# Batch norm's scale in fewer steps, x first on one queue, two weight tiles requested together, side work of ScalarE later

## The diff under test

- The scale: the root takes the variance straight from head and adds epsilon as its bias. VectorE forms var_half = -0.5 * (var + eps) beside it. For blocks 0 and 1 corr = (inv * var_half) * inv is one instruction for each block, and their scales come first; blocks 2 to 4 follow together, in three steps placed between later work.
- The two first loads change queues: x (blocks 0 and 1) is first on SyncE's queue, ahead of the first weights, and head goes to ScalarE's queue.
- GpSimd asks for weight tile 2 right behind tile 1; it no longer waits for the second part of x.
- ScalarE rounds weight tile 3 before it normalizes block 3 and copies block 2 of t; these, and the half turns of t, stand at later tiles. VectorE's centring of block 3 moves from tile 2 to tile 3, behind the product.
- Ten dummy matmuls instead of eight run at the start, and those between the steps follow the new semaphores.

```diff
-WARM_UP = 8
+WARM_UP = 10
...
-            sp.dma_start(head[:], head_rows).then_inc(head_in, 16)
+            sp.dma_start(v_tab[:, 0, 0:2, :], x_rows[:, 0:2, :]).then_inc(x_in[0], 16)
...
-                if 1 <= n <= 2:
-                    pool.wait_ge(x_in[n - 1], 16)
+                if n == 1:
+                    pool.wait_ge(x_in[0], 16)
...
-                act.wait_ge(scaled, 1)
+                act.wait_ge(scaled, min(blk, 2) + 1)
...
-            act.dma_start(v_tab[:, 0, 0:2, :], x_rows[:, 0:2, :]).then_inc(x_in[0], 16)
+            act.dma_start(head[:], head_rows).then_inc(head_in, 16)
...
-            act.wait_ge(bn_step, 1)
-            nc.scalar.activation(bn_work[:, 1, :], bn_work[:, 0, :], ACT.Sqrt).then_inc(bn_root, 1)
+            act.wait_ge(eps_set, 1)
+            act.wait_ge(head_in, 16)
+            nc.scalar.activation(bn_work[:, 1, :], bn[:, :, 3], ACT.Sqrt, bias=eps[:]).then_inc(bn_root, 1)
...
             for n in range(2, NT):
-                if n == 3:
-                    normalize(3)
-                    copy_t(2)
                 round_w(n)
                 if n == 2:
                     normalize(4)
                 round_feature(n)
 
-                if n in (2, 3):
-                    turn_half(0, n - 2)
-                if n in (4, 6):
-                    turn_half(1, n // 2 - 2)
+                if n in (3, 4):
+                    turn_half(0, n - 3)
+                if n == 4:
+                    normalize(3)
+                if n in (5, 6):
+                    turn_half(1, n - 5)
+                if n == 7:
+                    copy_t(2)
...
+            nc.vector.memset(eps[:], BN_EPS).then_inc(eps_set, 1)
...
+            def correct(blk):
+                col = slice(blk, blk + 1)
+                nc.vector.scalar_tensor_tensor(corr[:, col], inv[:, col], var_half[:, col], inv[:, col],
+                                               ALU.mult, ALU.mult).then_inc(corrected, 1)
+
+            def make_scale(blk):
+                col = slice(blk, blk + 1)
+                dve.wait_ge(corrected, blk + 1)
+                nc.vector.scalar_tensor_tensor(scale[:, col], corr[:, col], 1.5, inv[:, col], ALU.add, ALU.mult).then_inc(scaled, 1)
...
-            nc.vector.tensor_scalar(var_eps, bn[:, :, 3], BN_EPS, None, ALU.add).then_inc(bn_step, 1)
+            nc.vector.tensor_scalar(var_half, bn[:, :, 3], BN_EPS, -0.5, ALU.add, ALU.mult).then_inc(bn_var, 1)
             dve.wait_ge(x_in[0], 16)
             centre(0)
             dve.wait_ge(bn_root, 1)
-            nc.vector.reciprocal(inv, root).then_inc(bn_step, 1)
-            dve.wait_ge(bn_step, 2)
-            nc.vector.tensor_tensor(sq, inv, var_eps, ALU.mult).then_inc(bn_step, 1)
-
-            dve.wait_ge(bn_step, 3)
-            nc.vector.scalar_tensor_tensor(corr, sq, -0.5, inv, ALU.mult, ALU.mult).then_inc(bn_step, 1)
-            dve.wait_ge(bn_step, 4)
-            nc.vector.scalar_tensor_tensor(scale, corr, 1.5, inv, ALU.add, ALU.mult).then_inc(scaled, 1)
-
+            nc.vector.reciprocal(inv, root).then_inc(bn_inv, 1)
+            dve.wait_ge(bn_inv, 1)
+            dve.wait_ge(bn_var, 1)
+            correct(0)
+            correct(1)
+            make_scale(0)
+            make_scale(1)
...
             centre(1)
-            dve.wait_ge(scaled, 1)
+            nc.vector.tensor_tensor(sq[:, rest], inv[:, rest], var_half[:, rest], ALU.mult).then_inc(rest_step, 1)
+            dve.wait_ge(scaled, 2)
             dve.wait_ge(centred, 2)
             normalize(1)
+            dve.wait_ge(rest_step, 1)
+            nc.vector.tensor_tensor(corr[:, rest], sq[:, rest], inv[:, rest], ALU.mult).then_inc(rest_step, 1)
...
+            dve.wait_ge(rest_step, 2)
+            nc.vector.scalar_tensor_tensor(scale[:, rest], corr[:, rest], 1.5, inv[:, rest], ALU.add, ALU.mult).then_inc(scaled, 1)
...
-                if n == 2:
-                    centre(3)
                 if n < NT - 1:
                     product(n + 1)
+                if n == 3:
+                    centre(3)
...
-            for step in (2, 3, 4):
-                pe.wait_ge(bn_step, step)
-                keep_busy(1, HALF_BANK)
+            pe.wait_ge(bn_inv, 1)
+            keep_busy(1)
+            pe.wait_ge(corrected, 1)
+            keep_busy(1, HALF_BANK)
```

More of the change, by code:

```diff
@@ L186, in build @@
     warm = sb("warm", [1, 2])
+    eps = sb("eps", [P, 1])
     bank = ctx.enter_context(nc.psum_tensor("bank", [P, 8, BANK], f32))
@@ L216, in build @@
     warm_set, idle_set = sem("warm_set"), sem("idle_set")
-    bn_step, bn_root, centred, scaled, diag_ready = (sem(n) for n in ("bn_step", "bn_root", "centred", "scaled", "diag_ready"))
+    eps_set, bn_root, bn_var, bn_inv = (sem(n) for n in ("eps_set", "bn_root", "bn_var", "bn_inv"))
+    corrected, rest_step, centred, scaled, diag_ready = (sem(n) for n in ("corrected", "rest_step", "centred", "scaled", "diag_ready"))
     v_ready = [sem(f"v_ready{blk}") for blk in range(len(BLOCKS))]
@@ L603, in gate @@
                                                    ALU.max, ALU.mult).then_inc(gated, 1)
-            var_eps, root, inv, sq, corr, scale = (bn_work[:, i, :] for i in range(6))
+            var_half, root, inv, sq, corr, scale = (bn_work[:, i, :] for i in range(6))
             nc.vector.memset(idle[:], 0.0).then_inc(idle_set, 1)
             nc.vector.memset(warm[:], 1.0).then_inc(warm_set, 1)
+            nc.vector.memset(eps[:], BN_EPS).then_inc(eps_set, 1)
             nc.vector.memset(squeezed_parts[:].bitcast(f32), 0.0).then_inc(parts_cleared, 1)
@@ L618, in normalize @@
                 nc.vector.tensor_scalar(x, x, scale[:, blk:blk + 1], bn[:, blk, 1:2], ALU.mult, ALU.add).then_inc(v_ready[blk], 1)
+            def correct(blk):
[6 more added lines that the diff above has]
+                nc.vector.scalar_tensor_tensor(scale[:, col], corr[:, col], 1.5, inv[:, col], ALU.add, ALU.mult).then_inc(scaled, 1)
+            rest = slice(2, len(BLOCKS))
             dve.wait_ge(head_in, 16)
-            nc.vector.tensor_scalar(var_eps, bn[:, :, 3], BN_EPS, None, ALU.add).then_inc(bn_step, 1)
+            nc.vector.tensor_scalar(var_half, bn[:, :, 3], BN_EPS, -0.5, ALU.add, ALU.mult).then_inc(bn_var, 1)
             dve.wait_ge(x_in[0], 16)
```

## What the kernel has to compute

```python
# emb (2048, 320), 40 fields of 8; all pairs of fields: 780
x = (emb - bn_mean) * rsqrt(bn_var + BN_EPS) * bn_weight + bn_bias
V0 = x.reshape(B, 40, 8)
A = relu(relu(V0.mean(-1) @ se_w1.T) @ se_w2.T)      # a gate for each field
Vse = V0 * A[:, :, None]
def bilinear(V): t = V @ w_bl.T; return t[:, PAIR_I] * V[:, PAIR_J]
p = concatenate([bilinear(Vse), bilinear(V0)], 1)    # 12480 features
h = relu(p.reshape(B, -1) @ d_w1.T + d_b1)           # 12480 x 1024
h = relu(h @ d_w2.T + d_b2)                          # 1024 x 512
return sigmoid(h @ d_w3.T + d_b3)
```

## The kernel as it stood

| | before |
|---|---|
| time, median of 3 (lowest, highest) | 298.02 us (297.64, 301.11) |
| the profiled execution: its time, its span | 298.08 us, 296.5 us |
| spans of the 8 cores | 294.0 to 296.5 us |
| busy: TensorE, VectorE, ScalarE | 98%, 70%, 52% |
| TensorE's clock granted, core by core | 0.999 to 1.0 |
| TensorE's waits for others, all | 1.9, 1.3, 0.4 and 0.3 us |

### One profiled run, no edit

The page is one execution under the profiler, slowest core; times in us unless marked ns, Lnnn a source line. Parts: engine busy times, 40 slices in busy tenths (PEclk is TensorE's granted clock), DMA queues, the critical chain, the costliest instruction groups (busy, mean ns, idle before and its releaser), DMA issues.

```text
span 296.5 us, 5184 instructions; the slowest of 8 cores (294.0 to 296.5 us)
## 1 busy us (share of the span) xinstructions
PE 290.7 (98%) x1294; PEld 235.8 (80%) x1294; DVE 208.9 (70%) x354; ACT 152.9 (52%) x236; POOL 52.0 (18%) x103
## 2 busy tenths in 40 slices
PE   5999999999999999999999999999999999999996
PEld 1578878888888888888888888888888888888885
DVE  2767968996677667667767677667699967775342
ACT  2689635565544554455455544554776565443110
POOL 1221312222221221122122221221122112100000
PEclk9999999999999999999999999999999999999999
DMA  6499999999999989999879996968955655600000
GB/s 166 148 294 260 277 314 262 273 294 308 262 293 321 323 297 283 304 302 303 271 223 267 295 308 190 265 203 214 267 187 202 212 176 185 213 0 0 2 0 1
DMA packets 29834, 66.44 MB, mean 224 GB/s; under 512 B 4711, under 2 KB 15470, under 8 KB 29806
## 3 DMA queue, kind: packets, MB, share of 16 engines
q0 software_dynamic: 13968, 50.86, 55.5%
q1 hardware_dynamic: 15694, 14.99, 19.2%
q10 hardware_dynamic: 144, 0.26, 0.4%
HBM read 55.34 MB, written 0.00 MB: 187 GB/s over the span
## 4 chain that ended last, share of the span: by engine, by line
PE 88%; DMA 8%; SPq 1%; ACT 1%; issue 1%; DVE 0%; DVEq 0%; ACTq 0%
PE bank L760 26%; PE bank L763 26%; PE bank L766 26%; DMA t_twice<-t_tab 3%; DMA left<-t_twice 3%; DMA head<-head_rows 2%; PE bank L794 1%; PE bank L796 1%; PE bank L795 1%; PE bank L721 1%; PE bank L805 1%; SPq L306 1%; PE bank L812 1%; SPq L317 1%; PE bank L785 1%
## 5 line engine op out<-in xcount | busy, mean ns | idle before, releaser
L569 DVE TENSOR_TENSOR wlo<-wraw,whi 128x1024 fp32r<-128x1024 f32 x97 | 118.7, 1224 | 60.3 <-ACT whi L412 60.2
L412 ACT ACTIVATE whi<-wraw 128x1024 fp32r<-128x1024 f32 x97 | 102.7, 1059 | 96.7 <-PE bank L766 95.1
L760 PE MATMUL bank<-whi,phi 128*128 128x512 f32 x380 | 117.3, 390 | 0.3 <-ACT phi L425 0.3
L763 PE MATMUL bank<-wlo,phi 128*128 128x512 f32 x380 | 117.1, 389 | 0.0
L766 PE MATMUL bank<-whi,plo 128*128 128x512 f32 x380 | 117.1, 389 | 0.0
L403 POOL DMA_DIRECT2D wraw<-w x97 | 51.3, 529 | 203.8 <-DVE wlo L569 193.9
L760 PEld LDWEIGHTS bank<-whi,phi 128*128 128x128 f32 x380 | 71.0, 188 | 16.1 <-issue 1.6
L766 PEld LDWEIGHTS bank<-whi,plo 128*128 128x128 f32 x380 | 71.3, 188 | 14.9
L763 PEld LDWEIGHTS bank<-wlo,phi 128*128 128x128 f32 x380 | 71.3, 188 | 15.0 <-issue 0.3
L425 ACT ACTIVATE phi<-praw 128x256 fp32r<-128x256 f32 (+1 forms) x98 | 39.6, 404 | 16.8 <-DVE praw L565 13.2
L583 DVE TENSOR_TENSOR plo<-praw,phi 128x256 fp32r<-128x256 f32 x97 | 40.6, 418 | 0.0
(11 more groups left out here) (84 smaller groups left out, 86.6 us busy)
## 6 DMA issues: line engine op xcount, KB each, us to landing
wraw<-w POOLq DMA_DIRECT2D x97, 512.0 KB, 6.6
left<-t_twice SPq DMA_DIRECT2D x26, 128.0 KB, 5.8
w2raw<-w SPq DMA_DIRECT2D x8, 256.0 KB, 10.0
left<-t_twice SPq DMA_DIRECT2D x26, 64.0 KB, 6.0
t_twice<-t_tab SPq DMA_DIRECT2D x8, 128.0 KB, 8.5
within<-t_tab SPq DMA_DIRECT2D x10, 56.0 KB
within<-v_tab SPq DMA_DIRECT2D x10, 56.0 KB
wraw<-w SPq DMA_DIRECT2D x2, 256.0 KB, 5.0
```

The lines of the kernel that those rows point to most:

```text
L412: nc.scalar.activation(whi[:, n % W_RING, :], wraw[:, n % W_RAW, :], ACT.Copy).then_inc(w_hi, 1)
L569: nc.vector.tensor_tensor(wlo[:, n % W_RING, :], wraw[:, n % W_RAW, :], whi[:, n % W_RING, :].bitcast(f32), ALU.subtract).then_inc(w_lo, 1)
L760: nc.tensor.matmul(h1_bank(bt, h), whole, w[0][h], start=False, stop=False)
L763: nc.tensor.matmul(h1_bank(bt, h), whole, w[1][h], start=False, stop=False)
```

## A guess before measuring

The prediction took TensorE, 98% busy once begun, as the bound, leaving its first operand and one wait. 0.45 + 0.3, about 0.7 us of 298.0, gave 297.3 us, range 296.4 to 298.3.

## Timing with the edit

The edit hardly moved the run time (-0.39%).

| | before | after |
|---|---|---|
| time, median of 20 executions of each, taken side by side | 298.15 us | 297.53 us |
| ratio of the times, 95% interval | | 0.9961 [0.9945, 0.9976] |
| span of the slowest core in the profiled execution | 296.5 us | 295.2 us |
| spans of the 8 cores | 294.0 to 296.5 us | 293.3 to 295.2 us |
| busy: TensorE, VectorE, ScalarE | 98%, 70%, 52% | 98%, 71%, 52% |

The kernel became faster by 0.39%, about 1.2 us by the ratio (0.0039 x 298.15; the interval gives 0.7 to 1.6 us). The ratio leaves out executions that were disturbed, which the medians do not. The medians alone differ by 0.6 us, so the gain is 0.6 or 1.2 us by the way of summing up.

A forecast was written before the change was run, and what follows sets the result against it.

The forecast's parts named there:

- The scale, 0.45 us: Start of the kernel: ScalarE's first normalization, with it projections and first tile, some 0.45 us sooner than 7.75 us.
- the root could start 0.26 us sooner: Square root at the start: with epsilon as its bias, it starts where VectorE's addition did, 6.08 us instead of 6.34.
- The fewer steps behind the reciprocal: VectorE's small steps before the first normalization: one goes, 0.27 us, block 1's correction gives back up to 0.17.
- The wait at 43 us, 0.3 us: First shifted rotation: weight tile 3 rounded about 1 us sooner, copies keep pace, TensorE's only 0.3 us wait goes.
- The rival, weights coming later: First loads and paired weight tiles: TensorE starts about 0.3 us later or waits over 1 us; 298.5 us, no separate chance.

## Looking back

### Why the prediction was right in its sum and wrong in its largest term

It said 297.3 us, 0.7 us less, from 0.45 us for a shorter scale and 0.3 us for a wait of TensorE at 43 us; the kernel took 297.53 us in the median, and 1.2 us less by the ratio, by which the sum was too small by 0.5 us.

The main cause of the gain is that two things came sooner at once: the first tile, on the latest core at 9.80 us for 11.40, and the shifted copies, issued at 15.9 to 17.6 us for 18.1 to 20.0. With ScalarE's side work put back to its old places and all else changed, the first tile stayed early (by 9.72 us), the copies went back to 18.6 to 20.0 us, and the time was 1.0016 [0.9993, 1.0039] of before, against 0.9961 [0.9945, 0.9976] with the whole change: without the sooner copies the gain was gone. A part of that distance came from elsewhere, from longer waits for weight tile 1 (0.3 to 1.7 us against 0 to 1.1) and from single cores at a granted clock of 0.994 that ran to 297.5 to 298.8 us in four of twelve executions. With only what brings the first tile sooner (the exchange of the first loads, the shorter scale and the ten dummy matmuls) the time was 1.0002 [0.9969, 1.0034]; with only what brings weights and copies sooner (the paired request and the later side work) it was 0.9992 [0.9973, 1.0012]. The second interval touches that of the whole at its end (0.9973 and 0.9976), so that the sooner first tile is needed as well is likely, but less firmly shown.

- **The scale, 0.45 us: mis-sized.** The step that failed is that the root could start 0.26 us sooner and everything behind it too. The root does start with the landing of head, but the reciprocal behind it is in VectorE's order after the centring of block 0, which takes 0.41 us and, since the exchange, can itself wait for x; and the root with its bias takes 0.30 us for 0.21. Before, the reciprocal started 0.57 us behind the first use of head, at 6.65 us for 6.08:

```profile
6.65 0.19 DVE L625 RECIPROCAL bn_work<-bn_work 128x5 f32<-128x5 f32 x1
```

After, it was 0.58 us in the mean of the cores: the 0.26 us gave nothing. The fewer steps behind the reciprocal gave 0.15 us (0.95 us to the first normalization for 1.10), within the 0.1 to 0.27 us that the prediction had for them. From the first use of head to the first normalization it was 1.67 us before and 1.53 us after in the mean of the cores: 0.14 us. With the two first loads put back in their old places it was 1.39 us, so 0.28 us is what the shorter scale is worth when x is there. A reciprocal ahead of the centring was not tried.
- **Left out of the sum: head itself.** The prediction took the landing of head as given. Head was first used at 5.36 us in the mean of the cores before and at 4.62 after, at 6.42 and 5.49 on the latest. On the latest core the first tile came 1.6 us sooner: 0.93 by head, 0.15 by the scale, 0.54 since the projections took 1.15 us instead of 1.69. The profile of one core does not show that the cores differ by nearly 2 us here.
- **The wait at 43 us, 0.3 us: right in mechanism, too small in size.** No core has it any more, as forecast, with weight tile 3 rounded earlier. But its worth was reckoned by the wait that the trace of before showed. Once TensorE starts earlier the wait grows: with the two first loads exchanged and nothing else it was 0.72 and 1.19 us on the two slowest cores, and the time was 1.0010 [0.9992, 1.0029] of before. The early start showed no gain without this part.
- **The rival, weights coming later: it came in part.** With tiles 1 and 2 requested together, tile 1's weights took 6.0 us from the request, for 5.0 with tile 2 asked for later, and TensorE lost 0.59 + 0.32 us in tile 1 on the slowest core. Yet with tile 2 asked for later, as before, and all else changed, no gain was left (0.9999 [0.9974, 1.0023]): ScalarE then stood 2.1 to 3.0 us for tile 3's weights on four cores and was behind until 28 us, where TensorE lost 0.3 to 1.0 us on five cores.

The good sum is thus in part two errors against each other: a scale term of 0.45 us that was 0.14, and a start that came 1.6 us sooner of which new waits took a part.

Open stays how much the exchange adds: without it the rest gave 0.9976 [0.9954, 0.9999], which overlaps the whole. Open is also what ten dummy matmuls alone are worth: the first tile came 0.75 us sooner on the latest core of the profiled execution, 0.23 us of it since head was used sooner there, but the time was 1.0019 [0.9986, 1.0052], an interval too wide to tell.

### What to carry to other kernels

When an engine is busy to 98%, a sooner start is worth only as much as the other chain that feeds it can follow: look at what the engine will wait for next once it is earlier, and move that too (here neither half alone showed a gain, both together 0.39%). The time of an instruction's predecessor is not when it can start: look at what stands ahead of it in its own engine's order (here a root that could start 0.26 us sooner gained nothing, with a 0.41 us centring ahead of the reciprocal behind it). With several cores look at all of them before summing up: the slowest sets the time, and in the first microseconds they differed by 2 us.

### What the runs showed of the hardware

- **The small first load came sooner when the two first loads changed queues.** In four traces with head on SyncE's queue, ahead of weights, it was first used at 5.35 us in the mean of 32 cores and at 6.1 to 6.4 us on the latest; in five traces with head alone on ScalarE's queue at 4.79 us in the mean of 40 cores and at 5.4 to 5.7 us on the latest. The load of x moved the other way in the same edit; which of the two moves did it, and why, was not tried.
- **A request right behind another on the same queue slowed the first.** With the early start, ScalarE took up weight tile 1, for which it stood waiting, 5.2 us after its request in the mean of 16 cores where tile 2 was asked for later, and 6.2 us in the mean of 16 cores where it was asked for at once. Whether a request on another queue would do the same was not tried. The Trainium skill, page "DMA: Bandwidth & Descriptors", section "Queues, rings and completion order", says, where it treats the queues of SyncE and ScalarE, that the descriptors of one ring are consumed in order, but that a later one may finish its write before an earlier one; the two requests here are GpSimd's. Requests served strictly one after the other would not show this delay; the 1.0 us fits such an overlap, but no run here shows the inside of the queue.
- **After a short pause TensorE still ran at half rate.** After eight dummy matmuls and a pause of 1.2 to 1.6 us the four projections took 1.7 to 2.05 us; with no pause, or pauses of up to 0.7 us, 1.03 to 1.3. In between it went either way: 0.85 us and 2.05, 0.92 us and 1.10. The eight dummy matmuls ahead of the pause had themselves taken 3.57 us, some 0.45 us for each 512 columns, where two matmuls of layer 1 with 512 columns each start within 0.45 us: TensorE was at half rate before the pause, and the pause did not make it fall. The granted clock reads 1.00, the level of 2.4 GHz, on all of these stretches, the eight dummy matmuls among them, so that column does not show it. The Trainium skill, page "TensorE: Matmul & The Clock Gate", section "What's actually happening", says that a clock gate gives the array 1.2 or 2.4 GHz by how busy it has been; durations twice as long fit that, and no row here shows the gate itself.
